# A channel's sine term is made on VectorE from row and column tables instead of on TensorE

**Profile.** How to read it: one execution, slowest core, us unless ns; L and a number is a source line. 1 busy time by engine, 2 the same in 40 slices (tenths; PEclk the granted TensorE clock), 3 DMA queues, 4 the chain that set the end, 5 groups by cost and what they waited for, 6 DMA issues and landing times.

```text
span 6410.3 us, 673809 instructions
## 1 busy us (share of the span) xinstructions
PE 6212.8 (97%) x299008; PEld 6125.1 (96%) x299008; DVE 3766.7 (59%) x6208; ACT 4340.8 (68%) x9224; POOL 1313.1 (20%) x1038
## 2 busy tenths in 40 slices
PE   5999999999999999999999999999999999999998
PEld 5999999999999999999999999999999999999998
DVE  5555555555555555555555555555555555555554
ACT  4666666666666666666666666666666666666666
POOL 1222222222222222222222222222222222222221
PEclk9999999999999999999999999999999999999999
DMA  2222222222222222222222222222222222222222
GB/s 71 86 86 86 86 86 86 86 86 86 86 86 86 86 86 86 86 86 86 86 86 86 86 86 86 86 86 86 86 86 86 86 86 86 86 86 86 86 86 72
DMA packets 568426, 546.87 MB, mean 85 GB/s; under 512 B 37968, under 2 KB 565328, under 8 KB 568400
## 3 DMA queue, kind: packets, MB, share of 16 engines
q1 hardware_dynamic: 568400, 546.47, 27.3%
HBM read 274.75 MB, written 271.58 MB: 85 GB/s over the span
## 4 chain that ended last, share of the span: by engine, by line
PE 97%; issue 2%; DVE 1%; ACT 0%; DMA 0%; SPq 0%; POOL 0%; DVEq 0%; ACTq 0%; POOLq 0%
PE a_ps L435 34%; PE p_ps L435 29%; PE y_ps L435 29%; PE y_ps L451 5%; DVE up_band L363 0%; DVE angle L342 0%; DVE angle L344 0%; DVE phase L334 0%; ACT trig L253 0%; DVE turns L338 0%; DVE turns L340 0%; DVE angle L346 0%; DVE down_band L365 0%; DMA bias_cols<-in_L_conv_bias_dram 0%; POOL x_sum L240 0%
## 5 line engine op out<-in xcount | busy, mean ns | idle before, releaser
L384 DVE SCALAR_TENSOR_TENSOR z<-y_ps,leak 128x512 f32<-128x512 f32 x4096 | 2638.5, 685 | 1341.7 <-ACT leak L266 1341.6
L435 PE MATMUL y_ps<-up_band,a_sb 64*64 64x138 f32 (+2 forms) x65536 | 3016.9, 278 | 5.1 <-issue 4.7
L266 ACT ACTIVATE leak<-y_ps 128x512 f32<-128x512 f32 x4096 | 2240.8, 604 | 211.5 <-PE y_ps L435 211.4
L435 PE MATMUL p_ps<-down_band,z 64*64 64x40 f32 (+1 forms) x131072 | 2356.9, 223 | 11.3 <-issue 9.5
L435 PEld LDWEIGHTS p_ps<-down_band,z 64*64 64x64 f32 x131072 | 2336.4, 135 | 10.2 <-issue 10.1
L240 POOL TENSOR_TENSOR x_sum<-x_raw,f_sb 128x512 f32<-128x512 f32 x1024 | 1306.5, 1276 | 5049.5 <-DVE f_sb L392 4424.4
L435 PEld LDWEIGHTS y_ps<-up_band,a_sb 64*64 64x64 f32 x65536 | 2280.9, 133 | 41.5 <-issue 7.4
L435 PE MATMUL a_ps<-up_band,x_sum 64*64 64x138 f32 (+2 forms) x32768 | 1571.7, 281 | 149.2 <-issue 121.3
L435 PE MATMUL a_ps<-down_band,p_rows 64*64 64x40 f32 (+1 forms) x65536 | 1479.7, 223 | 2.7 <-ACT p_rows L280 1.2
L272 ACT COPY o_out<-a_ps 128x256 f32<-128x256 f32 x2048 | 662.4, 375 | 1196.8 <-PE a_ps L435 1196.8
L435 PEld LDWEIGHTS a_ps<-down_band,p_rows 64*64 64x64 f32 x65536 | 1367.2, 135 | 5.8 <-issue 5.8
(11 more groups left out here) (26 smaller groups left out, 39.4 us busy)
## 6 DMA issues: line engine op xcount, KB each, us to landing
x_raw<-in_x_dram SPq DMA_DIRECT2D x1024, 256.0 KB, 2.7
out_dram<-o_out SPq DMA_DIRECT2D x1024, 256.0 KB, 2.2
f_rows<-trig_dram SPq DMA_DIRECT2D x1024, 6.0 KB
trig_dram<-trig SPq DMA_DIRECT2D x8, 256.0 KB, 2.4
trig_dram<-ones SPq DMA_DIRECT2D x4, 128.0 KB, 1.8
trig_dram<-bias_wide SPq DMA_DIRECT2D x4, 128.0 KB, 1.7
up_taps<-in_L_conv_up_filter_dram SPq DMA_DIRECT2D x1, 6.0 KB, 2.3
down_taps<-_L_conv_down_filter_dram SPq DMA_DIRECT2D x1, 6.0 KB, 2.4
```

Source lines behind the costliest of these rows:

```text
L266: nc.scalar.mul(leak[i % 2][:, :], y_ps[i][:, :], SLOPE * GAIN).then_inc(leak_done, 1)
L384: nc.vector.scalar_tensor_tensor(z[n][:, i, :], y_ps[i][:, :], GAIN, leak[i % 2][:, :], ALU.mult, ALU.max).then_inc(z_done, 1)
L435: last = nc.tensor.matmul(outs[o][half * HALF:(half + 1) * HALF, lo:hi], data[row, where[k], col:col + HALF], band[row, start:start + hi - ...
```

**Old kernel.**

| what | before |
|---|---|
| median of 3 runs | 6414.84 us (6413.83 to 6424.86) |
| profiled execution: its own time | 6412.11 us |
| profiled execution: span | 6410.3 us |
| PE busy | 6212.8 us (97%) |
| VectorE (DVE) busy | 3766.7 us (59%) |
| ScalarE (ACT) busy | 4340.8 us (68%) |
| GpSimd (POOL) busy | 1313.1 us (20%) |
| DMA queue q1, share of 16 engines | 27.3% |
| mean granted TensorE clock | 0.998 |

**Computes.**

```python
# x: (2, 512, 256, 256) float32
lin = jnp.einsum('oc,chw->ohw', W, coord) + b[:, None, None]   # W0*column + W1*row + b
x = x + jnp.sin(lin)[None]                                     # layer 0
out = x + bias[None, :, None, None]                            # layer 1
out = _sep_upfirdn(out, up_filter * 2, 2, 1, UP_PAD)           # 256x256 -> 512x512, 12 taps, separable
out = jax.nn.leaky_relu(out, 0.2) * FLRELU_SCALE               # * sqrt(2)
out = _sep_upfirdn(out, down_filter, 1, 2, DOWN_PAD)           # 512x512 -> 256x256
```

**Modification.** The table of a channel in DRAM holds the cosine and sine of the column phase only. It is broadcast to all 128 partitions for each channel. A second table, sine and cosine of the row phase for all channels, stays in SBUF. VectorE makes `f_part = cos(column) * sin(row) + bias` (`f_first`) and `f_sb = sin(column) * cos(row) + f_part` (`f_second`), with the row value and the bias as one scalar per partition. The four matmuls of `sines` and the copy from `y_ps` are gone. TensorE's slot is split in `ups` and `downs`, in the same order of steps, and its loop body begins with `downs`, so the loop's seam stands ahead of `down_rows` instead of `up_rows`.

```diff
@@ tables
-    trig_dram = nc.dram_tensor("trig_dram", [C, ROWS, H + WID], f32).ap()
+    trig_dram = nc.dram_tensor("trig_dram", [C, 2, WID], f32).ap()
...
             def load_f_rows(c):
-
-                for row in (0, HALF):
-                    sp.dma_start(f_rows[row:row + ROWS, :], trig_dram[c, :, :]).then_inc(f_rows_loaded, 16)
+                sp.dma_start(f_rows[:, :, :], trig_dram[c, :, :].partition_broadcast(P)).then_inc(f_rows_loaded, 16)
...
+            for h in range(HT):
+                last = nc.vector.scalar_tensor_tensor(phase_rows[:, 0, h, :], w_wide[:, :, 1], coord_rows[:, h:h + 1],
+                                                      b_wide[:, :], ALU.mult, ALU.add)
+            chain(last)
+            chain(nc.vector.tensor_scalar(phase_rows[:, 1, :, :], phase_rows[:, 0, :, :], math.pi / 2, None, ALU.add))
+            reduce(phase_rows[:, :, :, :].rearrange("p q t c -> p (q t c)"),
+                   turns_rows[:, :, :, :].rearrange("p q t c -> p (q t c)"),
+                   angle_rows[:, :, :, :].rearrange("p q t c -> p (q t c)"), angle_rows_ready)
@@ GpSimd, sum_x
-                    pool.wait_ge(f_copied, c + 1)
+                    pool.wait_ge(f_made, c + 1)
@@ VectorE
-            def copy_f(c):
-
-                dve.wait_ge(f_made, c + 1)
+            def f_first(c):
+
+                dve.wait_ge(f_rows_loaded, 16 * c + 16)
+                reached(dve, f_made, c)
+                for t in range(HT):
+                    last = nc.vector.tensor_scalar(f_part[:, t, :], f_rows[:, 0, :], trig_rows[:, 0, t, bass.ds(c, 1)],
+                                                   bias_wide[:, bass.ds(c, 1)], ALU.mult, ALU.add)
+                last.then_inc(f_part_made, 1)
+
+            def f_second(c):
+
+                dve.wait_ge(f_part_made, c + 1)
                 reached(dve, x_summed, 2 * c)
                 for t in range(HT):
-                    last = nc.vector.tensor_copy(f_sb[:, t, :], y_ps[t][:, 0:WID])
-                last.then_inc(f_copied, 1)
+                    last = nc.vector.scalar_tensor_tensor(f_sb[:, t, :], f_rows[:, 1, :],
+                                                          trig_rows[:, 1, t, bass.ds(c, 1)], f_part[:, t, :],
+                                                          ALU.mult, ALU.add)
+                last.then_inc(f_made, 1)
 
             def slot(c, n, a_next=True, f_next=True):
                 m = 2 * c + n
                 if a_next:
                     copy_a1(m + 1, 1 - n)
+                if f_next and n == 1:
+                    f_first(c + 2)
                 leaky(m, n, 0)
+                if f_next and n == 1:
+                    f_second(c + 2)
                 leaky(m, n, 1)
-                if f_next and n == 1:
-                    copy_f(c + 2)
                 leaky(m, n, 2)
                 leaky(m, n, 3)
@@ TensorE
-            def sines(c, z_from):
-
-                pe.wait_ge(f_rows_loaded, 32 * c + 32)
-                reached(pe, z_done, z_from)
-                pe.sem_inc(steps_begun, 1)
-                for t in range(HT):
-                    row = slice(t * HALF, (t + 1) * HALF)
-                    for half in range(2):
-                        col = t * P + half * HALF
-                        last = nc.tensor.matmul(y_ps[t][half * HALF:(half + 1) * HALF, 0:WID],
-                                                f_rows[row, col:col + HALF], f_rows[row, H:H + WID],
-                                                start=True, stop=True, skip_group_check=True)
-                last.then_inc(f_made, 1)
...
-                    if f_done is not None:
-                        pe.wait_ge(f_copied, f_done)
-                    elif pair == 0:
+                    if pair == 0:
                         reached(pe, z_done, 4 * m - 2)
...
             with pe.Fori(2, C - 2) as c:
-                slot(c, 0)
-                slot(c, 1)
+                downs(c, 0)
+                ups(c, 1)
+                downs(c, 1)
+                ups(c + 1, 0)
```

More of the change, by code:

```diff
@@ L41, in filtered_lrelu_kernel @@
     CT = C // CP
-    ROWS = 3
     HALF = P // 2
-    trig_dram = nc.dram_tensor("trig_dram", [C, ROWS, H + WID], f32).ap()
+    trig_dram = nc.dram_tensor("trig_dram", [C, 2, WID], f32).ap()
     trig_store = trig_dram.rearrange("(t p) r n -> t p r n", t=CT)
@@ L62, in filtered_lrelu_kernel @@
         w_cols = sb("w_cols", [CP, CT, 2])
-        b_cols = sb("b_cols", [CP, CT])
-        b_quarter = sb("b_quarter", [CP, CT])
-        bias_cols = sb("bias_cols", [CP, CT])
+        w_wide = sb("w_wide", [P, C, 2])
+        b_wide = sb("b_wide", [P, C])
+        bias_wide = sb("bias_wide", [P, C])
         up_ones = sb("up_ones", [P, 280])
@@ L69, in filtered_lrelu_kernel @@
         down_band = sb("down_band", [P, DNW])
[L70 to L77, removed]
+        coord = sb("coord", [CP, WID])
+        coord_rows = sb("coord_rows", [P, HT])
+        phase = sb("phase", [CP, 2, WID])
+        turns = sb("turns", [CP, 2, WID])
+        angle = sb("angle", [CP, 2, WID])
+        trig = sb("trig", [CP, CT, 2, WID])
+        phase_rows = sb("phase_rows", [P, 2, HT, C])
+        turns_rows = sb("turns_rows", [P, 2, HT, C])
+        angle_rows = sb("angle_rows", [P, 2, HT, C])
+        trig_rows = sb("trig_rows", [P, 2, HT, C])
         x_raw = [sb(f"x_raw{n}", [P, HT, WID]) for n in range(2)]
@@ L86, in filtered_lrelu_kernel @@
         o_out = [sb(f"o_out{n}", [P, HT, WID]) for n in range(2)]
-        f_rows = sb("f_rows", [P, H + WID])
+        f_rows = sb("f_rows", [P, 2, WID])
+        f_part = sb("f_part", [P, HT, WID])
         a_ps = [pb(f"a_ps{t}", [P, UP]) for t in range(HT)]
@@ L99, in filtered_lrelu_kernel @@
         trig_ready = sem("trig_ready")
-        bias_made = sem("bias_made")
-        bias_rows_ready = sem("bias_rows_ready")
-        f_rows_cleared = sem("f_rows_cleared")
+        angle_rows_ready = sem("angle_rows_ready")
+        trig_rows_ready = sem("trig_rows_ready")
         first_rows_saved = sem("first_rows_saved")
@@ L107, in filtered_lrelu_kernel @@
         f_rows_loaded = sem("f_rows_loaded")
+        f_part_made = sem("f_part_made")
         f_made = sem("f_made")
-        f_copied = sem("f_copied")
         x_loaded = [sem(f"x_loaded{n}") for n in range(2)]
@@ L141, in _ @@
                 sp.dma_start(w_cols[:, :, :], W.rearrange("(t p) k -> p t k", t=CT)).then_inc(params_loaded, 16)
-                sp.dma_start(b_cols[:, :], b.rearrange("(t p) -> p t", t=CT)).then_inc(params_loaded, 16)
-                sp.dma_start(bias_cols[:, :], bias.rearrange("(t p) -> p t", t=CT)).then_inc(params_loaded, 16)
+            sp.dma_start(w_wide[:, :, :], W.partition_broadcast(P)).then_inc(params_loaded, 16)
+            sp.dma_start(b_wide[:, :], b.partition_broadcast(P)).then_inc(params_loaded, 16)
+            sp.dma_start(bias_wide[:, :], bias.partition_broadcast(P)).then_inc(params_loaded, 16)
             def load_x(c, n):
@@ L161, in save_rows @@
             def save_rows(t, saved):
[L162 to L165, removed]
+                sp.wait_ge(trig_ready, t + 1)
+                sp.dma_start(trig_store[t, :, :, :], trig[:, bass.ds(t, 1), :, :].rearrange("p t r n -> p (t r) n")
                              ).then_inc(saved, 16)
[L167 to L172, removed]
+            SAVES = 1
             save_rows(0, first_rows_saved)
             sp.wait_ge(first_rows_saved, 16 * SAVES)
-            sp.wait_ge(f_rows_cleared, 1)
             load_f_rows(0)
@@ L217, in _ @@
             nc.gpsimd.memset(down_ones[:, :], 0.0).then_inc(masks_made, 1)
-            nc.gpsimd.memset(f_rows[:, :], 0.0).then_inc(f_rows_cleared, 1)
             pool.wait_ge(masks_made, 2)
@@ L223, in _ @@
                                     base=-13, pattern=[[1, 156]], channel_multiplier=-1).then_inc(masks_made, 1)
-            nc.gpsimd.iota(coord[:, :], pattern=[[1, H]], base=0, channel_multiplier=0,
+            nc.gpsimd.iota(coord[:, :], pattern=[[1, WID]], base=0, channel_multiplier=0,
                            allow_small_or_imprecise_dtypes=True).then_inc(masks_made, 1)
[L228 to L231, removed]
+            nc.gpsimd.iota(coord_rows[:, :], pattern=[[P, HT]], base=0, channel_multiplier=1,
+                           allow_small_or_imprecise_dtypes=True).then_inc(masks_made, 1)
             def sum_x(c, n):
@@ L250, in _, with table @@
         def _(act):
-            with act.Fori(0, CT) as t:
+            def table(t):
                 act.wait_ge(angle_ready, t + 1)
@@ L254, in _ @@
                                      ACT.Sin).then_inc(trig_ready, 1)
+            table(0)
+            act.wait_ge(angle_rows_ready, 1)
+            nc.scalar.activation(trig_rows[:, :, :, :].rearrange("p q t c -> p (q t c)"),
+                                 angle_rows[:, :, :, :].rearrange("p q t c -> p (q t c)"), ACT.Sin).then_inc(trig_rows_ready, 1)
+            if CT > 1:
+                with act.Fori(1, CT) as t:
```

(72 more changed lines are left out.)

**Effect.** Faster: a run takes 6.8% less time than it did.

The kernel after takes 5987.18 us (median of 4 runs, 5984.24 to 5987.82) against 6419.12 us for the kernel before (6413.83 to 6424.86): a ratio of 0.9323, with a 95% interval of 0.9311 to 0.9334.

What follows compares the result with a forecast made beforehand. TensorE was taken to bound the kernel (97% of the last chain is PE). 6415 us less 230 for the sine product and 20 for the seam gave about 6165 us, with 8 chances in 10 for 6095 to 6215 us.

Steps and rivals of the forecast that it cites:

- TensorE sets the end, and a step taken off it is worth its time: Whole kernel: 97% of the chain that ended last is PE, so a removed step saves its time if no wait replaces it.
- The sine product's columns cost 0.45 us a channel, 230 us in all: TensorE, eight sine matmul instructions: start 3006.10, next step 3006.55, so 0.45 us held; 230 us over 512 channels.
- That those columns were all that the product cost: TensorE, sine product: its removal was priced at 0.45 us a channel, 230 us, with no wait ahead of it counted.
- The seam's move is worth 20 us: TensorE loop seam: costs 0.23 us of issue per body, 117 us in all; longer matmuls ahead should gain 20 us.
- VectorE has room for 1.0 us more a channel: VectorE, busy 59%: 1.0 us more per channel costs nothing while z comes in time; about 0.9 us of slack left.
- The larger broadcast: DMA: the larger broadcast of f_rows, 256 KB a channel, fits in a DMA load of 27%.
- The strongest way to slower, that short matmuls behind the seam starve: Loop seam: short matmuls behind it starve for instructions, kernel ends at 6440 us; slower by over 0.2% had chance 0.05.
- the 256 us that were feared: Loop seam: loss if it grew by 0.5 us to over 0.7 us, outweighing the 230 us gain.

**Why the prediction was right about the way and wrong about the size.**

The kernel became 432 us faster, 6419 to 5987 us. The forecast was 6165 us, with 6095 us as its lower end. The "product" is the sine product that TensorE made once per channel, the "seam" the place where one body of TensorE's loop ends and the next begins. Step by step:

**TensorE sets the end, and a step taken off it is worth its time.** Right. After the change PE holds 98% of the chain that ended last.

**The sine product's columns cost 0.45 us a channel, 230 us in all.** Right in itself. Eight matmul instructions of the same shape on constants, without waits, added to the kernel after, cost 221 us, and 212 us with the loop's seam in its old place. They stood two steps earlier in the slot than the product had.

**That those columns were all that the product cost.** This step failed. The product wrote two banks of `y_ps` that VectorE was still reading, so it had to wait for z: in the kernel before, z ended at 3005.95 us and the product began at 3006.10 us. From the start of the step ahead of it to the start of the step behind it were 1.05 us on average, where 0.44 to 0.51 us are usual without a product. The real product costs more than the same work on constants, by 146 us with the old seam (6423 against 6277 us) and by 61 us with the moved one (6269 against 6208 us). The 0.45 us between the starts of the product and of the step behind it had been read right; what was left out was the time ahead of the product.

**The seam's move is worth 20 us.** This step failed too. I took the 0.23 us in the idle brackets for the whole cost of the seam. Read from start to start, the step across it took 1.36 us instead of 0.90 us, a cost of 0.46 us a body. Behind the up steps' long matmuls the seam costs 0.27 us. That longer matmuls ahead of it would help was the right way; the size was wrong. Measured by itself, the move gives 155 us in the kernel with the product (6424 to 6269 us) and 77 us in the kernel without it (6064 to 5987 us).

**VectorE has room for 1.0 us more a channel.** Right. The operations took 407 and 480 ns, estimated at 430 and 480. z ended 0.88 us ahead of the step that needs it, forecast 0.9 us. That this number came out so well is in part luck: the slack had been 1.16 us before, not 1.0 us, and VectorE stood idle for 0.52 us ahead of these z operations until ScalarE was done, so its new work did not set their end directly. The larger broadcast, at a DMA share of 39.5%, cost nothing visible on TensorE.

**The strongest way to slower, that short matmuls behind the seam starve.** It did not happen. Four places of the seam were measured without the product. With long matmuls ahead of it the kernel takes 5964 us (long ones behind) or 5987 us (short ones behind), with short ones ahead 6064 or 6044 us. What stands ahead of the seam goes with 57 to 100 us. Short matmuls behind it cost 23 us where long ones stand ahead, and gain 20 us where short ones do: nowhere near the 256 us that were feared.

**The main cause of the outcome.** The product's leaving TensorE is the main cause: with the seam in its old place it saved 360 us (6424 to 6064 us), with the seam already moved 282 us (6269 to 5987 us), against the forecast 230. The seam's move is the second: 77 to 155 us, against the forecast 20. TensorE's body fell from 12.35 to 11.51 us in 508 bodies. Undone one part at a time, the 436 us between the medians measured beside these runs (6423 to 5987 us) are 146 us for what the product costs beyond its work, 212 us for its columns, and 77 us for the seam. The order of undoing matters: 78 us belong to the product and the old seam together.

**What stays argued.** That long matmuls ahead are what makes a seam cheap fits all four places, but a place has more than its matmul length: with it change the waits around the seam and where the loop's body begins in the stream of instructions, and no run holds these fixed. The measured pattern would fit a stock of issued work that TensorE uses up while its sequencer comes through the branch: 64 short matmuls last 0.90 us, 32 long ones 0.92 us, so half as many instructions cover the same time. No run shows such a stock by itself. On this the Trainium skill, "Advanced Engine Details and Errata", section "Engine Queue Depths", gives TensorE a queue of 64 instructions and adds that tiling complicates it. Counting a weight load and a matmul as two, an estimate from that page is 32 pairs, 0.45 us of short matmuls or 0.92 us of long ones. The trace agrees in direction, as the seam's excess is 0.46 us behind short matmuls and 0.27 us behind long ones, but no run here shows the queue's depth. On the branch itself the Trainium skill, "Runtime: NRT & Kernel Launch", section "Instruction fetch mechanics", says that a taken branch to a page outside the fetched window must fetch it first; no run here tells fetch time from the branch's own time.

**What stays open.** Of the 146 us that the real product costs beyond the same work on constants, with the seam in its old place, about 0.14 us a channel stands at the product and its wait: 1.05 us from start to start, against 0.48 us without it and 0.43 us for the columns. That is 72 us. A like amount, 0.15 us a body, stands in the slot behind the seam in the kernel before: on average its first three steps took 0.50, 0.54 and 0.48 us against 0.48, 0.46 and 0.46 us with the product on constants, and a later one 0.51 against 0.48 us. The second of them, `up_cols`, waits for the copied sine term, but VectorE's copy had ended at 3007.67 us, over 1.1 us before that step's first matmul. With the seam moved that step takes 0.46 us, with the same wait. Why it is dearer behind the seam was not found. The two products also differ in place, in the banks they write and in the copy, and no run takes these one by one.

**What to carry to other kernels.**

Price a step on the bounding engine by starts, from the step ahead of it to the step behind it, and compare with the same step where the extra is absent; its own rows leave out the wait ahead of it. Price a loop's seam the same way: the idle brackets held half of it here. The place of the seam in a TensorE loop can be chosen: try several, the ones behind the steps with the longest matmuls first, as 100 us of 6064 us hung on it in this kernel. And look for what a removed step had waited for: here it was a buffer that another engine was still reading.

**What the runs showed of the hardware that was not expected.**

A seam can cost time with no idle time marked: between long matmuls the step behind it took 0.57 instead of 0.46 us, with no idle time in brackets.

A wait that was met just as TensorE itself came free still cost time: the step ahead of the product would have been over when z ended (both at 3000.71 us in the kernel with the seam moved alone), and the product began 0.14 us later. In the kernel before the distance was 0.15 us too, for the median channel.

In every kernel whose body begins in the middle of a slot, one `down_rows` step away from the seam took 1.00 instead of 0.90 us on average, the one ahead of the steps of the next channel (in the timeline of the kernel after from 3000.64 to 3001.63, against 3006.58 to 3007.48). It is 0.1 us x 508, 51 us. No engine's result came late there: GpSimd had ended the sum that the next step reads over 8 us before, and ScalarE had emptied the banks that it writes 0.5 us before. In the kernels whose body begins with `up_rows` that place is the seam itself, and the step takes 1.36 us, 0.46 us more than usual. Where the seam stands between short steps elsewhere in the slot it costs 0.36 us, and this place 0.10 us. So the 0.46 us may be these two together. No run shows that, and the cause of the 0.10 us is open.
